# Last stage of a group-norm, spectral-convolution and whitening kernel: conv spectrum widened on four row tiles, then spread over the rows by 64-row tiles

### What does this kernel compute?

```python
def _L0_conv_ref(x, weight_re, weight_im, bias):
    ...
    x_freq = jnp.fft.rfft2(x, axes=(-2, -1))
    ...
    core = jnp.einsum('bhixy,hioxy->bhoxy', xf[:, :, :, :m_x, :m_y], weight[:, :, :, :m_x, :m_y])
    ...
    x_out = jnp.fft.irfft2(out_freq, s=(H, W), axes=(-2, -1))
    return x_out + bias

def _L1_conv_ref(x):
    ...
    cov = jnp.einsum('gmn,gkn->gmk', fg, fg) / denom
    ...
    chol = jnp.linalg.cholesky(cov)
    inv_sqrt = jax.vmap(lambda L: jax.scipy.linalg.solve_triangular(L, eye, lower=True))(chol)
    f_hat = jnp.einsum('gmk,gkn->gmn', inv_sqrt, fg)
    ...

x = x + _L0_conv_ref(_gn(x), L0_conv_weight_re, L0_conv_weight_im, L0_conv_bias)
x = x + _L1_conv_ref(_gn(x))
```

### What was edited?

The spectrum of four pairs (without its constant mode) is transposed in one go, with modes along the width on 32 rows for each pair. One f32 matmul for each pair, on its 32-row tile, widens it to 256 columns (bank 0 or 1); ScalarE copies that to `g_sb` and adds the constant mode as a bias. Four f32 matmuls of 64 rows and 256 columns for each pair then spread it over the image rows, two on rows 0 to 63 into bank 2 and two on rows 64 to 127 into bank 3, where the transposes of x lie. The fp32r split is gone. The rows of the spectrum are ordered by channel first; the transposed x lies in one bank for each channel. The whitening matrix is made by one VectorE operation of 128 x 128 instead of one on ScalarE and one on GpSimd of 128 x 256, and VectorE makes results 512 columns at a time. The first loads of x for the last stage are issued earlier. The diff, with the removed functions left out (they are above):

```diff
     cj[KY] = 0.0
...
+    chan, par, trig, i = np.unravel_index(np.arange(P), (2, 2, 2, NI))
     kx = 2 * i + par
     hk_row = hk[trig * KX + kx]
...
+    put("hc", hk_row.reshape(2, 2, 2 * NI, H)[0, :, :, 0:P].transpose(2, 0, 1))
     ew = np.zeros((P, 2, 2, BL // 2))
     for par in range(2):
         ew[:, par, :, 0:(KY + 1 - par) // 2] = wj.reshape(2, KY, W)[:, par::2, 0:P].transpose(2, 0, 1)
     put("ew", ew)
...
+    put("hk_rows", hk_row.reshape(P, H // 2, 2).transpose(0, 2, 1))
+    put("eye64", np.tile(np.eye(KH), (2, 1)))
     put("e0", cj[:, None] * wj, slice(0, KW))
     put("e1", cj[:, None] * wj, slice(1, KW + 1))
     rot = np.zeros((P, P))
...
+    y = np.tile((cj[:, None] * wj).reshape(2, KY, W)[:, 1:KY].reshape(BL, W), (KG, 1))
...
         qt, qtp = sb("qt", [KW, KW + 1]), sb("qtp", [KW, P])
         cov, covg = sb("cov", [P, 2 * BL]), sb("covg", [P, 2 * BL])
         fac = sb("fac", [M, M])
...
+        whit, msum = sb("whit", [P, 2, P]), sb("msum", [P, 2, P])
 
         with nc.sbuf_tensor("spectrum", [P, NP * KW], f32) as reg1:
             D, _ = cut(reg1, 0, NP, KW)
 
         o_sb = sb("o_sb", [P, 4, 4, W])
...
         xt_sb = sb("xt_sb", [P, 2, 2, 512])
...
+        wp = sb("wp", [P, 2, 2, KH])
+        cs, ct = sb("cs", [P, 4, 2, NI]), sb("ct", [P, P])
+        g_sb = sb("g_sb", [P, 4, W])
+        mwhit, whit64 = sb("mwhit", [P, 4, W]), sb("whit64", [P, 2, KH])
 
         names = """tab_in beta_in beta_zero
             x_in0 x_in1 x_in2 x_in3 x_used0 x_used1 x_used2 x_used3 gram_mm gram_copied sum_made diff_made xh_mm xh_copied xw_made xt_mm xt_copied dt_mm dt_copied d_mm d_copied
...
+
+            def load(t, j):
+                sp.dma_start(x_re[:, 2 * j:2 * j + 2], x_rows[:, ds(t * 8 + 2 * j, 2)]).then_inc(S[f"x_re_in{j}"], 16)
+
+            sp.wait_ge(*nth("q_mm", NU))
+            for j in range(4):
+                load(0, j)
...
+            def turned_back(t):
+
+                pe.wait_ge(*nth("cs_ready", t + 1))
+                pe.wait_ge(*nth("g_ready", t * 4))
+                mm(bank[0][:, 0:P], cs[:, :, :, :].rearrange("p q t k -> p (q t k)"), T("eye"), is_transpose=True,
+                   **one).then_inc(S["ct_mm"], 1)
+
+            def widened(t, q0):
+
+                if q0 == 0:
+                    pe.wait_ge(*nth("ct_ready", t + 1))
+                else:
+                    pe.wait_ge(*nth("g_ready", t * 4 + 2))
+                for q in (q0, q0 + 1):
+                    r = slice(BL * q, BL * q + BL)
+                    mm(bank[q % 2][:, 0:W], ct[r, :], ey[r, :], skip_group_check=True,
+                       **one).then_inc(S["g_mm"], 1)
 
             def turn(t, q):
 
                 pe.wait_ge(*nth(f"x_re_in{q}", t * 16 + 16))
+                for c in range(2):
+                    pe.wait_ge(*nth("xt2_copied", t * 8 + 2 * q + c - 1))
+                    for half in range(2):
+                        for r in range(2):
+                            ins = mm(bank[2 + c][:, H * half + P * r:H * half + P * r + P],
+                                     x_re[:, 2 * q + c, r, P * half:P * half + P], T("eye"),
+                                     start=half == 0 and r == 0, stop=False, is_transpose=True, skip_group_check=True)
+                ins.then_inc(S[f"x_re_used{q}"], 1)
+                pe.wait_ge(*nth("g_ready", t * 4 + q + 1))
                 for half in range(2):
...
                     for c in range(2):
...
+                        k = slice(KH * c, KH * c + KH)
+                        ins = mm(bank[2 + c][:, H * half:H * half + H], g_sb[k, q, P * half:P * half + P],
+                                 T("hk_rows")[k, :], start=False, stop=True, skip_group_check=True)
+                        if half == 1:
+                            ins.then_inc(S["xt2_mm"], 1)
 
             def whitened(t, q):
                 e = q % 2
                 pe.wait_ge(*nth("w_ready", t * 4 + q + 1))
                 pe.wait_ge(*nth("xt2_copied", t * 8 + 2 * q + 2))
+                pe.wait_ge(*nth("o_ready", t * 8 + 2 * q - 2))
+                pe.sem_inc(S["o_begun"], 1)
                 for c in range(2):
...
                     for r in range(2):
                         for half in range(2):
                             for rows in range(2):
                                 k = slice(KH * rows, KH * rows + KH)
                                 for cols in range(2):
...
+                                    h0, at = H * half + P * r + KH * cols, H * c + P * r + KH * half
+                                    ins = mm(bank[4 + 2 * e + rows][KH * cols:KH * cols + KH, at:at + KH],
+                                             xt_sb[k, e, c, h0:h0 + KH], wp[k, e, half],
+                                             start=c == 0 and r == 0 and half == 0, stop=True, skip_group_check=True)
+                ins.then_inc(S["o_mm"], 1)
 
             def four(t, first=False, last=False):
 
                 for q in range(4):
                     turn(t, q)
...
+                    if not last:
+                        if q == 0:
+                            turned_back(t + 1)
+                        elif q < 3:
+                            widened(t + 1, 2 * q - 2)
                     if q >= 1:
                         whitened(t, q - 1)
                     elif not first:
                         whitened(t - 1, 3)
 
...
+            pe.wait_ge(*nth("ey_in", 16))
+            turned_back(0)
+            widened(0, 0)
+            widened(0, 2)
             four(0, first=True)
             with pe.Fori(1, NP // 4 - 1) as t:
                 four(t)
...
+            def turned_back(t):
+                act.wait_ge(*nth("ct_mm", t + 1))
+                act.wait_ge(*nth("g_mm", t * 4))
+                copy(ct[:, :], bank[0][:, 0:P]).then_inc(S["ct_ready"], 1)
+
+            def widened(t, q, first=False):
+                act.wait_ge(*nth("g_mm", t * 4 + q + 1))
+                if not first:
+                    act.wait_ge(*nth("xt2_mm", t * 8 + 2 * q - 6))
+                nc.scalar.activation(g_sb[:, q], bank[q % 2][:, 0:W], ACT.Identity,
+                                     bias=tmp[:, ds(t * 4 + q, 1)]).then_inc(S["g_ready"], 1)
 
             def four(t, last=False):
                 for q in range(4):
...
+                    act.wait_ge(*nth("o_mm", t * 4 + q - 1))
+                    for c in range(2):
+                        act.wait_ge(*nth("xt2_mm", t * 8 + 2 * q + c + 1))
+                        copy(xt_sb[:, q % 2, c], bank[2 + c][:, :]).then_inc(S["xt2_copied"], 1)
+                    if not last:
+                        if q == 0:
+                            turned_back(t + 1)
+                        elif q == 1:
+                            widened(t + 1, 0)
+                            widened(t + 1, 1)
+                        else:
+                            widened(t + 1, q)
+
+            act.wait_ge(*nth("c0_ready", 1))
+            turned_back(0)
+            for q in range(4):
+                widened(0, q, first=True)
             with act.Fori(0, NP // 4 - 1) as t:
                 four(t)
             four(NP // 4 - 1, last=True)
...
+            pool.wait_ge(*nth("c0_ready", 1))
+
+            def terms(t):
+                pool.wait_ge(*nth("ct_mm", t))
+                nc.gpsimd.tensor_copy(cs[:, :, :, :],
+                                      C[:, ds(t * 4, 4)].rearrange("p q (t k) -> p q t k", t=2)[:, :, :, 1:KY]
                                       ).then_inc(S["cs_ready"], 1)
 
...
+            with pool.Fori(0, NP // 4) as t:
+                terms(t)
...
+            ch(v.tensor_scalar(tmp[:, :], C[:, :, 0], 1.0 / AREA, None, ALU.mult))
+            dve.sem_inc(S["c0_ready"], 1)
+            dve.wait_ge(*nth("whit_in", 16 * 16))
+            for rows in range(2):
+                k = slice(KH * rows, KH * rows + KH)
+                ch(v.tensor_copy(whit64[k], whit[k, :, KH * rows:KH * rows + KH]))
+
+            def mixed(t, q):
+
+                dve.wait_ge(*nth("o_mm", t * 4 + q - 1))
+                v.scalar_tensor_tensor(out=wp[:, q % 2], in0=whit64[:, :, :], scalar=r1[:, ds(t * 4 + q, 1)],
+                                       in1=T("eye64").unsqueeze(1).to_broadcast([P, 2, KH]),
+                                       op0=ALU.mult, op1=ALU.add).then_inc(S["w_ready"], 1)
 
             def result(t, q):
+                e = q % 2
                 dve.wait_ge(*nth(f"out_stored{q}", t * 16))
...
+                dve.wait_ge(*nth("o_mm", t * 4 + q + 1))
+                for rows in range(2):
+                    part = lambda a: a.rearrange("p (n k w) -> p k n w", k=2, w=KH)[:, rows]
+                    v.scalar_tensor_tensor(
+                        out=part(o_sb[:, q].rearrange("p a w -> p (a w)")),
+                        in0=bank[4 + 2 * e + rows][:, :].rearrange("p (n w) -> p n w", w=KH),
+                        scalar=m1[:, ds(t * 4 + q, 1)],
```

(141 more changed lines are left out.)

### What does the profiler show before the change?

How to read it: one execution, slowest core, us unless ns; L and a number is a source line. 1 busy time by engine, 2 the same in 40 slices (tenths; PEclk the granted TensorE clock), 3 DMA queues, 4 the chain that set the end, 5 groups by cost and what they waited for, 6 DMA issues and landing times.

```text
span 3666.7 us, 208270 instructions
## 1 busy us (share of the span) xinstructions
PE 3063.6 (84%) x84741; PEld 2066.9 (56%) x84741; DVE 2587.4 (71%) x4935; ACT 1637.8 (45%) x3624; POOL 1400.6 (38%) x1690
## 2 busy tenths in 40 slices
PE   4888888888888643256669999999999999999999
PEld 2555555555555433122247777776777777677776
DVE  3988899898888833755556666666666666666666
ACT  1433344333333322100046666666666666666665
POOL 2666666666656511445412222222222222222222
PEclk7999999999999855589989999999999999999999
DMA  9999999999999767189858889888888888888888
GB/s 207 299 296 294 300 301 302 292 299 296 295 287 287 211 84 94 13 283 355 278 187 299 299 299 300 298 299 299 300 298 299 300 299 299 298 301 297 300 299 289
DMA packets 761471, 1002.03 MB, mean 273 GB/s; under 512 B 103728, under 2 KB 464320, under 8 KB 761408
## 3 DMA queue, kind: packets, MB, share of 16 engines
q1 hardware_dynamic: 733760, 917.19, 81.0%
q10 hardware_dynamic: 27648, 83.90, 9.3%
HBM read 639.66 MB, written 361.28 MB: 273 GB/s over the span
## 4 chain that ended last, share of the span: by engine, by line
PE 63%; DVE 14%; issue 12%; DMA 5%; ACT 2%; POOL 2%; SPq 1%; DVEq 1%; POOLq 0%; ACTq 0%; another core or an unknown queue 0%
PE bank L634 15%; PE bank L614 15%; PE bank L604 12%; PE bank L618 7%; DVE reg L881 4%; DMA reg<-gram_d 4%; PE bank L444 4%; PE bank L455 4%; DVE reg L874 3%; DVE gmask L897 3%; PE bank L463 2%; PE bank L541 2%; PE bank L479 1%; ACT xh L670 1%; SPq L310 1%
## 5 line engine op out<-in xcount | busy, mean ns | idle before, releaser
L788 POOL TENSOR_TENSOR reg<-reg 128x512 f32<-128x512 f32 x512 | 752.5, 1471 | 499.1 <-PE bank L455 412.8
L670 ACT ACTIVATE xt_sb<-bank 128x512 f32<-128x512 f32 x1024 | 612.2, 598 | 700.0 <-PE bank L618 661.4
L1107 DVE SCALAR_TENSOR_TENSOR o_sb<-bank,m,mwhit 128x256 f32<-128x256 f32 x2048 | 846.6, 476 | 1.7 <-PE bank L634 1.7
L841 POOL TENSOR_TENSOR wp<-wr,tab 128x256 f32<-128x256 f32 x512 | 326.3, 637 | 1359.4 <-PE bank L634 1353.1
L1098 DVE SCALAR_TENSOR_TENSOR v_r<-v_h,tab,bank 102x512 fp32r<-102x512 f32 x512 | 382.8, 748 | 610.7 <-ACT v_h L670 610.7
L634 PEld LDWEIGHTS bank<-wp,xt_sb 64*64 64x64 f32 x32768 | 524.8, 134 | 398.6 <-issue 398.5
L881 DVE TENSOR_TENSOR reg<-xh 128x128 f32<-128x128 f32 x1024 | 592.3, 617 | 144.2 <-ACT xh L670 130.8
L614 PE MATMUL bank<-tab,reg 128*128 128x128 f32 x4096 | 644.2, 279 | 22.5 <-issue 21.9
L634 PE MATMUL bank<-wp,xt_sb 64*64 64x64 f32 x32768 | 595.1, 221 | 0.8 <-DVE o_sb L1107 0.8
L614 PEld LDWEIGHTS bank<-tab,reg 128*128 128x128 f32 x4096 | 470.3, 140 | 101.8 <-issue 40.9
L604 PE MATMUL bank<-tab,cs 128*102 128x512 f32 x1024 | 525.4, 594 | 1.9 <-DVE ey_r L1090 1.9
(11 more groups left out here) (124 smaller groups left out, 2261.5 us busy)
## 6 DMA issues: line engine op xcount, KB each, us to landing
reg<-in_x_dram SPq DMA_DIRECT2D x256, 1024.0 KB, 8.5
reg<-in_x_dram SPq DMA_DIRECT2D x512, 512.0 KB, 3.9
out_dram<-o_sb SPq DMA_DIRECT2D x512, 512.0 KB, 3.0
xh_d<-xh ACTq DMA_DIRECT2D x128, 512.0 KB
reg<-xh_d SPq DMA_DIRECT2D x128, 512.0 KB, 5.9
gram_d<-gram ACTq DMA_DIRECT2D x64, 256.0 KB
reg<-gram_d SPq DMA_DIRECT2D x64, 256.0 KB, 4.8
spec_d<-psu SPq DMA_DIRECT2D x512, 8.5 KB
```

Of the source, the lines that this page charges most:

```text
L670: copy = lambda o, i, **k: nc.scalar.activation(o, i, ACT.Copy, **k)
L788: nc.gpsimd.tensor_tensor(out=halves[:, q % 2, 1], in0=x_in[:, 2 * q:2 * q + 2, 0], in1=x_in[:, 2 * q:2 * q + 2, 1], op=ALU.subtract).then ...
L1107: ins = v.scalar_tensor_tensor(out=by_rows(o_sb[:, q, 2 * c:2 * c + 2])[:, rows], in0=bank[4 + 2 * c + rows][:, 0:W].rearrange("p (g w) -> ...
```

### How long did it take before?

| what | value |
|---|---|
| median of 3 runs | 3667.38 us |
| the profiled execution's own span | 3666.7 us |
| TensorE busy | 3063.6 us, 84% of the span |
| VectorE busy | 2587.4 us, 71% |
| ScalarE busy | 1637.8 us, 45% |
| GpSimd busy | 1400.6 us, 38% |
| HBM traffic | 1002.03 MB, mean 273 GB/s |
| L1107, 2048 instructions | 846.6 us, 476 ns each |
| L670, x copies in the last stage, 1024 instructions | 612.2 us, 598 ns each |

### What was predicted before the run?

The prediction took TensorE in the last stage as the bound: 1.18 us added for 1.33 removed brings a pair from 3.45 to 3.30 us, saving 77 us over 512 pairs. It forecast 3590 us, range 3510 to 3685.

### Did it help?

Run time went up by 1.7%.

The changed kernel takes 3720.15 us (median of 4 runs, 3714.82 to 3730.13) against 3660.2 us for the kernel before (median of 4 runs with the new ones, 3651.3 to 3667.76). The ratio is 1.0169, with a 95% interval of 1.0141 to 1.0198: 1.7% slower, where about 2% faster was forecast.

What follows compares the result with a forecast made beforehand.

Steps and rivals of the forecast that it cites:

- TensorE bounds the last stage: In the last stage TensorE is the limit, 3.45 us a pair; what the other engines save is off the path.
- The removed work: On TensorE in the last stage, fp32r products of 0.47 us and the expansion of 0.86 go: 1.33 us a pair.
- the price of the added work: On TensorE in the last stage: spreads 0.92, half a pair of widenings 0.23, transpose 0.03, together 1.18 us a pair.
- The spreads on two row tiles run side by side: In the last stage, four spreads on two row tiles take 0.92 us (0.86 if perfect), against 1.72 in a row.
- Two stretches of the kernel before: Evidence of overlap on TensorE: whitening 1.09 us against 3.44, four f32 matmuls on column tiles 0.64 against 1.72.
- The strongest way to a slower time: Last stage: row tiles do not overlap, 4.27 us a pair, near 4090 us; chance of slower by over 0.5%: 0.16.
- The earlier first loads: Loads of x for the last stage, issued earlier, may give a few us beyond the 77 saved.
- DMA comes close: In the last stage DMA has 3.1 us of work a pair; 3.30 still fits at share 0.94, little below would.

### Why was the prediction wrong?

The main cause: the change puts new stretches of another tile shape into TensorE's stream, and each costs 0.15 to 0.2 us beside its matmuls. (A stretch is a run of matmuls of one kind; its tile shape is the part of the array that one matmul occupies: 128 x 128 for the transposes, 64 x 128 for the spreads, 32 x 128 for the widenings, 64 x 64 for the whitening.) In a trip of four pairs there are four new stretches of spreads (0.20 us over their streaming), two of widenings (0.20) and one transpose (0.15): 1.35 us, 173 us over 128 trips. The matmuls alone would have saved 1.33 - 1.10 = 0.23 us a pair, 118 us. The difference is the 55 us by which the last stage got longer. Shown by undoing it in part: with the widenings on 64-row tiles, the shape of the spreads before them, the kernel took 3667.64 us instead of 3720.15, and with the transpose of the spectrum moved among the other transposes as well 3652.69, with as many matmuls and columns as before.

- *TensorE bounds the last stage, and what the other engines save does not count.* Right. TensorE was busy 1088.58 of 1100 us after; in that stretch VectorE's busy time fell by 30% and ScalarE's by 32%, for nothing.
- *The removed work is 1.33 us a pair.* Right: no stretch that stayed got shorter or longer (the whitening 1.09, the transposes 1.03).
- *The step that failed is the price of the added work: 0.92 us for the spreads (0.86 if the two row tiles overlap perfectly), 0.23 for half a pair of widenings and 0.03 for a fourth of a transpose, 1.18 in all.* These were counted from columns, with a small margin on the first two and nothing for bringing TensorE to another tile shape. They measured 1.06, 0.63 / 2 = 0.32 and 0.26 / 4 = 0.07 us, 1.44 in all. That moved the sum from 0.15 us a pair gained to 0.11 lost.
- *The spreads on two row tiles run side by side.* Right, and even perfectly: with a second set of the same spreads behind the first, the stretch took 1.93 us instead of 1.06, 0.87 us more. The other 0.19 us of the first set is paid once for the stretch, whatever it holds.
- *Two stretches of the kernel before show that tiles overlap.* They do, but both were longer than perfect overlap, and the excess was not priced: the whitening took 1.09 us where four perfect tiles need 0.86, and four matmuls on column tiles 0.64 us in the records where 0.43 would do. In the first the 0.23 us is of the size of a change of shape; the second also holds the modelled drain of the records. And the chain of waits before had the price in plain sight: the four transposes behind the whitening took 0.59 us, the next four, behind a product over 102 rows and 128 columns of the array, 0.44.
- *The strongest way to a slower time was tiles that do not overlap, near 4090 us.* Slower it was, but not by that: the tiles overlap.
- *The earlier first loads may give a few us.* Not seen. Before the last stage TensorE waits 36 us for the whitening matrix in both kernels (36.2 before, 36.0 after), not for x. The first whitening started at 1862.1 to 1877.7 us in four profiled executions with the earlier loads, and at 1866.1 and 1873.1 in two without.
- *DMA comes close at 3.30 us a pair.* Not put to the test: no kernel here got below 3.49 us a pair (13.95 us a trip, at a DMA share of 0.89, with both the widenings on 64-row tiles and the transpose moved).

The Trainium skill, in "TensorEngine Tiling (Array Packing)", section Tiling Modes, under Key Properties, says: "Mode switching requires drain". It adds that this holds for changing the tiling mode, not just the tile. The trace agrees: no extra time between matmuls on two tiles of one shape (0.87 us for a second set of spreads, 0.86 by its columns), about 0.2 us at a change. The page gives no time for it.

Open: the 0.20 us of the spreads themselves, 512 times or about 102 us by the measured stretches, was not removed in any run. It was shown to be paid once for a stretch; that it is the change of shape is argued from the widenings and the transpose, where the same excess went away with the change. That the 32-row shape of the widenings adds something of its own beside the change was not separated from it; the equal 0.20 of the 64-row spreads speaks against it.

### What carries over to other kernels?

On TensorE, count stretches of one tile shape as well as columns: here each change cost 0.15 to 0.2 us, as much as 90 to 120 f32 columns at 0.86 us for 512. By these numbers row tiles pay when a stretch is long or when its neighbours have the same shape. So put work into the shape of what stands before it, even with rows of zeros (two widenings took 0.43 us and not 0.63), and move small transposes to other transposes (0.11 us and not 0.26). When a measured stretch is longer than its columns, ask whether the excess is per column or per stretch before it is scaled to another size: doubling the stretch tells.

### What was not expected of the hardware?

Two 64-row tiles gave twice the f32 throughput within a stretch (0.87 us for four matmuls of 256 columns, against 1.72 in a row by the price of the full array). Rows that meet zeros cost nothing: two widenings over 64 rows each, 32 of them against zeros, took 0.43 us behind work of their shape, the price of 256 columns. The cost of a change of shape lay half before the first matmul of the new shape and half behind its start (0.10 us each for the widenings). A pure reorder of the kernel before that added two changes of shape a pair cost 0.25 us in TensorE's stream and 0.47 us more in a wait for VectorE that had not been there.
